# Attention scores over 56 and 59 array rows, two heads side by side in the two halves of TensorE's array

### What is the reference?

```python
x = L0_attn_x                                   # (8, 512, 128) float32
# attention
h = layernorm(x)
q, k, v = (h @ W for W in (Wq, Wk, Wv))         # split in 16 heads of 8
s = einsum('bqhd,bkhd->bhqk', q * 8 ** -0.5, k)
s = where(causal, s, -inf)
o = einsum('bhqk,bkhd->bqhd', softmax(s), v)
x = x + o @ Wo + bo
# experts
h = layernorm(x)
probs = softmax(h @ gate_w.T)
topk_probs, topk_idx = top_k(probs, 2)
hidden = relu(einsum('th,ehf->tef', h, w1) + b1)   # F = 512
all_out = einsum('tef,efh->teh', hidden, w2) + b2
x = x + sum(all_out[topk_idx] * topk_probs)
```

### What was edited?

Seven of the nine pairs of parts are kept, so a head's rows are 7 x 8 = 56, and three more rows hold the parts of its own maximum (59 in all, with K's rows at -1). Two heads of a group lie in partitions 0 to 58 and two in 64 to 122; tasks of a single head go in the order 0, 2, 1, 3. The four diagonal 128-column score blocks of the first query tile, in one bank before, are in two banks of two heads, so a step has 11 + 1 score tasks. The stores write each part once for every product that uses it (7 parts of 128 KB instead of 3), so that a step loads Q and K with four transfers instead of six. The place of a row is written as an integer by the reduction itself, with no cast behind it. Clearing of Q's and K's rows and the rows of -1 by ScalarE (eight and four instructions) become four instructions.

```diff
-PART_ROWS = (0, 64, 32)
-QK_ROWS = 96
-SHIFT0 = 96
+HALVES, HH = 2, GH // 2
+HALF = P // HALVES
+Q_PART = (0, 0, 0, 1, 1, 1, 2)
+K_PART = (0, 1, 2, 0, 1, 2, 0)
+PRODUCTS = len(Q_PART)
+QK_ROWS = PRODUCTS * HD
+ST_ROWS = QK_ROWS + PARTS
...
+TURNS = (0, 2, 1, 3)
 SCORE_TASKS = (
-    [[(3, h, 0)] for h in range(GH)]
-    + [[(2, h, 0)] for h in range(GH)]
-    + [[(0, h, h * P) for h in range(GH)]]
-    + [[(1, h, 0), (1, h + 1, 2 * P)] for h in range(0, GH, 2)]
+    [[(3, h, 0)] for h in TURNS]
+    + [[(2, h, 0)] for h in TURNS]
+    + [[(0, h, 0), (0, h + 1, P)] for h in range(0, GH, HH)]
+    + [[(1, h, 0), (1, h + 1, 2 * P)] for h in range(0, GH, HH)]
 )
 PROB_TASKS = (
-    [[(0, h, 0)] for h in range(GH)]
-    + [[(1, h, 0), (3, h, 3 * P)] for h in range(GH)]
-    + [[(2, h, 0), (2, h + 1, 2 * P)] for h in range(0, GH, 2)]
+    [[(0, h, 0)] for h in TURNS]
+    + [[(1, h, 0), (3, h, 3 * P)] for h in TURNS]
+    + [[(2, h, 0), (2, h + 1, 2 * P)] for h in range(0, GH, HH)]
 )
...
-        Qs = sb("Qs", [P, GROUPS, GH, T], BF16)
-        Ks = sb("Ks", [P, GROUPS, GH, T], BF16)
+        Qs = sb("Qs", [P, GROUPS, HH, T], BF16)
+        Ks = sb("Ks", [P, GROUPS, HH, T], BF16)
...
+        def rows_of(dst, g, half, rows=QK_ROWS):
+            return dst[half * HALF:half * HALF + rows, g, :, :].rearrange("r h t -> r (h t)")
+        def load_k(eng, b, g, halves=range(HALVES)):
+            for half in halves:
+                eng.dma_start(rows_of(Ks, g, half), k_dram[b, :, g * HALVES + half].rearrange("n (d h) t -> n d (h t)", h=HH))\
+                    .then_inc(qk_loaded[g], 16)
...
+        def store_parts(eng, dram, parts, part_of, b, stored):
+            for i in range(PARTS):
+                places = [n for n in range(PRODUCTS) if part_of[n] == i]
+                first, apart = places[0], places[1] - places[0] if len(places) > 1 else 1
+                eng.dma_start(dram[b, first:places[-1] + 1:apart].rearrange("n c r t -> (c r) n t"),
+                              parts[:, b % 2, i, :].unsqueeze(1).to_broadcast([P, len(places), T])).then_inc(stored[b % 2], 16)
...
             def load_shift(s, g):
                 sp.wait_ge(shiftT_copied, s + 1)
-                sp.dma_start(Qs[SHIFT0:SHIFT0 + SHIFTS, g, :, :],
-                             shiftT[:, g % 2, :].unsqueeze(1).to_broadcast([SHIFTS, GH, T])).then_inc(shift_loaded[g], 16)
+                for half in range(HALVES):
+                    r0, r = half * HALF + QK_ROWS, half * PARTS * HH
+                    sp.dma_start(Qs[r0:r0 + PARTS, g, :, :], shiftT[r:r + PARTS * HH, g % 2, :]).then_inc(shift_loaded[g], 16)
...
-            def clear_rows(dst, g):
-                rows = dst[0:QK_ROWS, g, :, :].rearrange("p h t -> p (h t)").bitcast(F32)
-                act.activation(rows, zeros[0:QK_ROWS, 0:1].to_broadcast([QK_ROWS, GH * T // 2]), ACT.Copy).then_inc(rows_cleared, 1)
+            def set_rows(g):
+                rows = Ks[:, g, :, :].rearrange("p h t -> p (h t)")
+                act.activation(rows, zeros[:, 0:1].to_broadcast([P, HH * T]), ACT.Copy, bias=-1.0).then_inc(rows_set, 1)
...
-                    last = pe.matmul(psS[:, bank, c0:c0 + n], Qs[0:QK_ROWS, g, h, j * P:n], Ks[0:QK_ROWS, g, h, 0:n],
-                                     start=True, stop=alone)
+                    r0 = h // HH * HALF
+                    last = pe.matmul(psS[:, bank, c0:c0 + n], Qs[r0:r0 + QK_ROWS, g, h % HH, j * P:n],
+                                     Ks[r0:r0 + QK_ROWS, g, h % HH, 0:n], start=True, stop=alone)
                     if not alone:
                         last = pe.matmul(psS[:, bank, c0 + n - P:c0 + n], identb[:, :], mask_qk[:, :], start=False, stop=True)
...
-                    last = pe.matmul(psT[:, bank, c0:c0 + T - i * P], Ks[0:ST_ROWS, g, h, i * P:(i + 1) * P],
-                                     Qs[0:ST_ROWS, g, h, i * P:T], start=True, stop=s < STEPS - 1)
+                    r0 = h // HH * HALF
+                    last = pe.matmul(psT[:, bank, c0:c0 + T - i * P], Ks[r0:r0 + ST_ROWS, g, h % HH, i * P:(i + 1) * P],
+                                     Qs[r0:r0 + ST_ROWS, g, h % HH, i * P:T], start=True, stop=s < STEPS - 1)
...
-                sc(8)
+                sc(8, 9)
...
-                sc(9)
+                sc(10)
                 probs(s, b, g, 7)
...
-                sc(10)
+                sc(11)
                 probs(s, b, g, 9)
...
-                    dve.wait_ge(place_step, b * 2 + 1)
-                    dve.tensor_reduce(dstf[:, :, :], prod[:, :, :, :], AX_X, ALU.add).then_inc(place_step, 1)
-                if part == 2:
-                    dve.wait_ge(place_step, b * 2 + 2)
-                    dve.tensor_copy(place[:, b, :, :], dstf[:, :, :]).then_inc(placed, 1)
+                    dve.wait_ge(place_step, b + 1)
+                    dve.tensor_reduce(place[:, b, :, :], prod[:, :, :, :], AX_X, ALU.max).then_inc(placed, 1)
```

More of the change, by code:

```diff
@@ L23 @@
 PARTS = 3
-PART_ROWS = (0, 64, 32)
-QK_ROWS = 96
-SHIFT0 = 96
+HALVES, HH = 2, GH // 2
[5 more added lines that the diff above has]
+ST_ROWS = QK_ROWS + PARTS
 SHIFTS = PARTS * GH
-ST_ROWS = SHIFT0 + SHIFTS
 VW = 32
@@ L176, in layer @@
         mask_qk = mask_row[:, T - P:]
-        own = sb("own", [P, GH], BF16)
         zeros, no_root = sb("zeros", [P, 1]), sb("no_root", [P, 1])
@@ L192, in layer @@
         mrest = sb("mrest", [P, 2, CH, GH])
-        mparts = sb("mparts", [P, 2, CH, PARTS, GH], BF16)
+        mparts = sb("mparts", [P, 2, CH, HALVES, PARTS, HH], BF16)
         shiftT = sb("shiftT", [SHIFTS, 2, T], BF16)
@@ L233, in layer @@
         prod = sb("prod", [P, TOPK, CH, E])
-        dstf = sb("dstf", [P, TOPK, CH])
         picks = sb("picks", [P, CH, E], BF16)
@@ L268, in layer @@
         token_y = nc.dram_tensor("token_y", [YROWS, D], F32, kind="Internal").ap()
-        q_dram = nc.dram_tensor("q_parts", [BATCH, PARTS, GROUPS, HD * GH, T], BF16, kind="Internal").ap()
-        k_dram = nc.dram_tensor("k_parts", [BATCH, PARTS, GROUPS, HD * GH, T], BF16, kind="Internal").ap()
+        q_dram = nc.dram_tensor("q_parts", [BATCH, PRODUCTS, GROUPS * HALVES, HD * HH, T], BF16, kind="Internal").ap()
+        k_dram = nc.dram_tensor("k_parts", [BATCH, PRODUCTS, GROUPS * HALVES, HD * HH, T], BF16, kind="Internal").ap()
         psS = ps("psS", [P, RING, 512])
@@ L285, in layer @@
         wperm, consts, const_step = sem("wperm"), sem("consts"), sem("const_step")
-        slots_set, rows_cleared, zeros_set = sem("slots_set"), sem("rows_cleared"), sem("zeros_set")
+        rows_set, zeros_set = sem("rows_set"), sem("zeros_set")
         ln = sem("ln")
@@ L323, in layer @@
         y_scattered = sems("y_scattered", Y_RING)
-        QK_LOADS = 2 * PARTS * 16
-        Q_STORES, K_STORES = 16, 16
+        QK_LOADS = 2 * HALVES * 16
+        SHIFT_LOADS = HALVES * 16
+        Q_STORES, K_STORES = PARTS * 16, PARTS * 16
         TURNED = E + E * FC + 2 * P
[L329 to L337, removed]
-        def load_q(eng, b, g):
-            for a in range(PARTS):
-                eng.dma_start(rows_of(Qs, g, a), q_dram[b, :, g].rearrange("i (d h) t -> d i (h t)", h=GH)).then_inc(qk_loaded[g], 16)
+        def rows_of(dst, g, half, rows=QK_ROWS):
[4 more added lines that the diff above has]
+                    .then_inc(qk_loaded[g], 16)
+        def load_q(eng, b, g):
+            for half in range(HALVES):
+                eng.dma_start(rows_of(Qs, g, half), q_dram[b, :, g * HALVES + half].rearrange("n (d h) t -> n d (h t)", h=HH))\
+                    .then_inc(qk_loaded[g], 16)
+        def store_parts(eng, dram, parts, part_of, b, stored):
[4 more added lines that the diff above has]
+                              parts[:, b % 2, i, :].unsqueeze(1).to_broadcast([P, len(places), T])).then_inc(stored[b % 2], 16)
         def last_results(eng, first):
@@ L391, in store_q @@
                 sp.wait_ge(qsplit_done, b + 1)
-                sp.dma_start(q_dram[b].rearrange("i g r t -> (g r) i t"), qparts[:, u, :, :]).then_inc(q_stored[u], 16)
+                store_parts(sp, q_dram, qparts, Q_PART, b, q_stored)
             def store_k(b):
@@ L396, in store_k @@
                 sp.wait_ge(ksplit_done, b + 1)
-                sp.dma_start(k_dram[b].rearrange("i g r t -> (g r) i t"), kparts[:, u, :, :]).then_inc(k_stored[u], 16)
+                store_parts(sp, k_dram, kparts, K_PART, b, k_stored)
             def load_shift(s, g):
                 sp.wait_ge(shiftT_copied, s + 1)
-                sp.dma_start(Qs[SHIFT0:SHIFT0 + SHIFTS, g, :, :],
-                             shiftT[:, g % 2, :].unsqueeze(1).to_broadcast([SHIFTS, GH, T])).then_inc(shift_loaded[g], 16)
+                for half in range(HALVES):
+                    r0, r = half * HALF + QK_ROWS, half * PARTS * HH
+                    sp.dma_start(Qs[r0:r0 + PARTS, g, :, :], shiftT[r:r + PARTS * HH, g % 2, :]).then_inc(shift_loaded[g], 16)
             store_k(0)
             store_q(0)
```

(76 more changed lines are left out.)

### What did one profiled run look like?

How to read it: one execution, slowest core, us unless ns; L and a number is a source line. 1 busy time by engine, 2 the same in 40 slices (tenths; PEclk the granted TensorE clock), 3 DMA queues, 4 the chain that set the end, 5 groups by cost and what they waited for, 6 DMA issues and landing times.

```text
span 526.9 us, 14330 instructions
## 1 busy us (share of the span) xinstructions
PE 468.9 (89%) x4121; PEld 330.4 (63%) x4121; DVE 416.6 (79%) x1519; ACT 358.0 (68%) x782; POOL 286.2 (54%) x579
## 2 busy tenths in 40 slices
PE   3898999999999999999999999989787789999981
PEld 1644646656545555555565556459677689998971
DVE  6888888998998999899898898875656555557865
ACT  7476777767767876876877858875546457776750
POOL 5513454454666766666667665725555555545532
PEclk9859999999999999999999999999999899999997
DMA  7324233133233233233233325812122222225553
GB/s 226 127 85 132 70 101 105 52 105 100 71 110 114 73 102 115 79 100 111 85 99 117 92 81 172 232 46 64 52 71 78 82 67 74 70 83 176 178 171 101
DMA packets 49453, 54.92 MB, mean 104 GB/s; under 512 B 6563, under 2 KB 41553, under 8 KB 49376
## 3 DMA queue, kind: packets, MB, share of 16 engines
q1 hardware_dynamic: 44736, 45.18, 29.6%
q0 software_dynamic: 4320, 8.47, 4.8%
q10 hardware_dynamic: 320, 0.36, 0.2%
HBM read 34.96 MB, written 17.90 MB: 100 GB/s over the span
## 4 chain that ended last, share of the span: by engine, by line
PE 54%; DVE 26%; ACT 6%; issue 6%; another core or an unknown queue 4%; DMA 3%; POOL 1%; ACTq 1%; POOLq 0%; SPq 0%; DVEq 0%
PE psO L1046 11%; DVE psS L1360 9%; PE psS L1009 8%; PE psT L1208 7%; DVE maxs L1363 6%; PE psM L1219 5%; PE psO L1219 5%; PE psT L1022 4%; PE psS L1208 2%; ACT PT L822 2%; PE psS L1198 2%; PE psS L1012 1%; DVE xn L1289 1%; DVE maxs L1360 1%
## 5 line engine op out<-in xcount | busy, mean ns | idle before, releaser
L822 ACT ACTIVATE PT<-psT 128x512 f32<-128x512 f32 x320 | 172.4, 597 | 70.7 <-PE psO L1046 45.8
L1360 DVE CUSTOM_DVE_ANT_0 psS<-mask_row,psS 128x512 f32<-128x512 bf16 (+1 forms) x232 | 142.8, 624 | 27.5 <-PE psS L1009 27.3
L1009 PE MATMUL psS<-Ks,Qs 96*128 96x128 bf16 (+3 forms) x512 | 134.2, 310 | 11.4 <-DVE maxs L1363 6.4
L598 POOL TENSOR_SCALAR_AFFINE_SELECT PT<-PT 128x512 f32<-128x512 f32 x124 | 76.7, 633 | 70.2 <-ACT PT L822 68.4
L706 POOL DMA_INDIRECT token_y<-Qs,y_row x71 | 70.9, 998 | 75.9 <-DVE Qs L1761 41.8
L1022 PE MATMUL psT<-Qs,Ks 108*128 108x384 bf16 (+3 forms) x512 | 109.0, 299 | 2.8 <-ACT PT L822 2.1
L1009 PEld LDWEIGHTS psS<-Ks,Qs 96*128 96x128 bf16 x512 | 50.6, 99 | 56.3 <-DVE maxs L1363 25.4
L629 POOL DMA_INDIRECT sorted_x<-xn,place x64 | 63.2, 987 | 30.8 <-issue 11.3
L1363 DVE TENSOR_REDUCE maxs<-psS 128x2 f32<-128x512 f32 (+3 forms) x120 | 76.2, 671 | 3.3 <-PE psS L1012 2.6
L1046 PE MATMUL psO<-PT,Vs 128*32 128x512 f32 (+3 forms) x1024 | 75.8, 436 | 0.5 <-ACT PT L822 0.5
L1022 PEld LDWEIGHTS psT<-Qs,Ks 108*128 108x128 bf16 x512 | 44.0, 97 | 30.0 <-ACT PT L822 9.9
(11 more groups left out here) (260 smaller groups left out, 749.8 us busy)
## 6 DMA issues: line engine op xcount, KB each, us to landing
Qs<-q_parts SPq DMA_DIRECT2D x96, 96.0 KB
Ks<-k_parts SPq DMA_DIRECT2D x95, 96.0 KB
xs_t<-sorted_x SPq DMA_DIRECT2D x71, 65.0 KB
w_sb<-in_L_ffn_w SPq DMA_DIRECT2D x16, 256.0 KB
k_parts<-kparts SPq DMA_DIRECT2D x8, 384.0 KB, 3.2
q_parts<-qparts SPq DMA_DIRECT2D x8, 384.0 KB, 3.4
x_all<-in_L_attn_x SPq DMA_DIRECT2D x8, 256.0 KB, 4.9
v_all<-token_y SPq DMA_DIRECT2D x4, 512.0 KB
```

What stands on the lines that cost most here:

```text
L598: pool.affine_select(out=square, in_=square, compare_op=ALU.is_ge, fill=0.0, base=0, pattern=[[0, GH], [1, P]], channel_multiplier=-1).the ...
L822: act.activation(PT[:, n * T:(n + 1) * T], psT[:, bank, :], ACT.Exp).then_inc(prob_done[bank], 1)
L1009: last = pe.matmul(psS[:, bank, c0:c0 + n], Qs[0:QK_ROWS, g, h, j * P:n], Ks[0:QK_ROWS, g, h, 0:n], start=True, stop=alone)
L1360: dve.tensor_tensor_reduce(src, mask_row[:, (CH - 1 - j) * P:], src, 1.0, NEG, ALU.add, ALU.max, maxs[:, par, j, h:h + 1]).then_inc(scores ...
```

### What were the times without the change?

| | before |
|---|---|
| median of 3 runs | 508.55 us |
| the profiled execution, its span | 526.9 us |
| TensorE (PE) busy | 468.9 us, 89% |
| VectorE (DVE) busy | 416.6 us, 79% |
| ScalarE (ACT) busy | 358.0 us, 68% |
| GpSimd (POOL) busy | 286.2 us, 54% |
| chain that ended last | PE 54%, DVE 26%, ACT 6%, issue 6%, DMA 3% |
| loads of Q and K parts | 96 and 95 of 96.0 KB |
| stores of Q and K parts | 8 and 8 of 384.0 KB, 3.4 and 3.2 us to landing |

### What was expected?

TensorE and VectorE were taken to bind together, VectorE alone after the change; about 0.3 us a step over 30 steps (9 us) plus 1 us at the start gave 498 us, range 485 to 514.

### What happened to the run time?

The kernel now needs 13.8% more time.

The changed kernel takes 578.69 us (576.01 to 580.47, 4 runs) against 508.39 us (the three runs of before and a fourth): the ratio is 1.138, with a 95% interval of 1.134 to 1.142. That is 70.3 us more, and outside the range.

What follows compares the result with a forecast made beforehand.

Steps and rivals of the forecast that it cites:

- the term for these changes: Mask products after score products, and 16 turns of array shape a step: put at 0.5 us a step for all.
- the overlap of the two halves: Score and transposed-score products on alternating array halves overlap, taking 1.2 to 1.5 us a step from TensorE.
- The prediction's own unfavourable case: 16 shape changes cost 0.1 to 0.16 us each, bank waits lose the pairing: 0.5 us more a step, 524 us; slower 0.22.
- a gain of 1 us: At the kernel's start, where the chain holds 1.89 us of clearing K rows: 1 us saved.
- VectorE sets the step: In attention steps of about 10 us, VectorE with some 9.2 us of work becomes the limit once TensorE is relieved.
- VectorE's own wait for score products: VectorE's idle time before score products, 0.9 us a step, shrinks by about 0.3 us a step over 30 steps.
- VectorE's small terms: Splitting the four-head maximum adds about 0.15 us a step; dropping the cast of places saves 0.2 us a step.

### Why was the prediction wrong?

The prediction was 498 us, faster with a chance of 0.70, and the kernel takes 578.69 us, 70.3 us more than before.

**The main cause is the change of the array's shape around the mask products.** Each score product of the first two query tiles is followed by a mask product, which adds the causal mask to its diagonal block and takes all 128 rows of the array. With score products of 56 rows, TensorE goes from one shape to the other and back, 16 times a step (a step is four heads of one sequence, some 10 us), and at full clock neighbouring 128-column products start 0.16 us apart where it was 0.06 us. The kernel before, with only its mask products cut to 64 rows so that the shapes differ from the 96-row scores, takes 555.19 us, 46.6 us more, though it computes less. The changed kernel, with the masks cut to the scores' own half of the array, takes 537.23 us, 41.5 us less than with full-height masks. One way the changes of shape make 66% of the loss, the other way 59%.

**The step of the prediction that failed is the term for these changes.** It named them and put 0.5 us a step for all 16, some 0.03 us each. Measured, it is 16 x 0.10 = 1.6 us a step, more than the 1.2 to 1.5 us that the overlap of the two halves was estimated to give. Waits hide a part of it: with the changes alone, 23 steps of the kernel before take 254.53 instead of 229.45 us, 1.1 us more each. The prediction's own unfavourable case used 0.1 to 0.16 us for each change and ended at 524 us: there the price was right, but 16 times the price is 1.6 to 2.6 us a step, and the sum stopped at half a microsecond.

**The start was taken for a gain of 1 us and is a loss of 13.5 us.** The first value product (exponentials times V), from which the steps are counted here, starts at 62.45 instead of 48.96 us. Ahead of it the changed kernel runs 48 mask products, between 28.2 and 60.8 us and all at 1.2 GHz, where a change costs 0.11 us; 96 changes are 10.6 us, by an estimate from these numbers. Changing only the height of the masks in the kernel before gives 62.33 us, so the changes of shape are enough for this loss. A part of it is the clock: with these changes alone TensorE was counted busy for all of the 36 us from 26 to 62 us and had half the clock throughout; in the kernel before the granted clock reached its upper level between 38 and 40 us, in the changed one between 64 and 66 us. The gain was expected from fewer instructions of ScalarE that clear and set rows. They stand in the chain that ended last with 3.78 us for K's rows, where it was 1.89 us, and the first score product starts at 27.69 instead of 26.09 us.

**The clock was left out of the sum.** In the kernel before it stands at 1.00 from the first value product to the end of the attention. In the changed one it is 0.91 over 23 steps and 0.81 over the last ones, and the worst step grew from 11.08 to 16.72 us at a mean clock of 0.72. What brings it down is shown only in part:

- The changes of shape have a hand in it. With them alone in the kernel before, the clock stayed at half from 26 to 62 us, and yet over the 23 steps it was 0.99. With the masks of the changed kernel cut to half height, the step of 16.72 us takes 10.80 us at full clock.
- They are not all of it. The changed kernel with half-height masks, free of the 16 changes, still has 0.915 on average and is 28.6 us slower than before. With all scores, transposed scores and masks of the kernel before on 64 rows, and no overlap, the kernel took 530.20 us, 22.4 us more, and the clock fell in some steps. So half-filled products go with a lower clock; the few changes to full height that remain in both kernels are not separated from this.
- Idle time of TensorE does not explain it by itself. In the worst step TensorE was busy for 2.12 of the 4 us ahead of the fall, but in the last steps the clock also fell after 3.74 busy us in 4, and the kernel before kept the full clock over a stretch with 1.95 busy us in 5. Doubling four of the half-height products of a step, where TensorE idled, left the time at 538.55 us, within the spread of the runs; the mean clock of these runs was 0.924 to 0.937, where three of the four without the doubled products had 0.915 to 0.917.

The Trainium skill says in "TensorE: Matmul & The Clock Gate", Part 1, that a hardware monitor sets the clock by how busy TensorE has been recently. The fall after the stretch with 2.12 busy us in 4 agrees with that; the start with 36 of 36 us counted busy at half clock does not, if busy is what the profile counts. How much of the remaining 29 us is due to half-filled rows and how much to idle time stays open.

**The overlap of the two halves is real, and it is worth little.** Products of different halves start 0.01 us apart. With the heads in plain order, which breaks some of the pairs, the kernel takes 590.38 us (582.67 to 593.34), 11.7 us more than the changed kernel, whose highest run is 580.47 us. With half-height masks TensorE's busy time in four steps fell from 38.3 to 36.4 us, but the steps took 41.21 instead of 40.49 us. That VectorE sets the step once TensorE is relieved was forecast and holds: its maxima end TensorE's waits. What doesn't hold is that VectorE's own wait for score products, 0.9 us a step before, would shrink by 0.3 us. Between 100 and 300 us it waited 17.4 us for them in the kernel before, 33.1 us in the changed one and 27.5 us in the one with half-height masks. In the last of these the weight loads of the score products waited 38.7 us for maxima, where it was 20.1 us before: what TensorE saved it spent waiting.

**VectorE's small terms were right and didn't matter.** The two maxima of two heads take 2 x 418 instead of 685 ns, 0.15 us more a step as forecast. The cast of 875 ns is gone and the integer reduction takes 209 ns.

### What carries over to other kernels?

Before splitting TensorE's array in halves, count the products of another height in between: in this kernel each change cost 0.10 us, as much as 240 columns at full clock (two products of 512 columns start 0.43 us apart), and 16 changes ate more than the pairs were estimated to give. Give such helpers (masks, identities) the same height, or collect them. And ask who takes the results: here VectorE was busy for 9.2 of 10 us already, so faster products mostly bought idle time. Look at the granted clock as well as at busy time: with half-filled products or changes of shape TensorE ran at half clock in stretches in which it was counted busy nearly throughout.

### What was not expected of the hardware?

- A 128-column product starts 0.06 us after its neighbour of the same height and 0.16 us after one of another height, at 2.4 GHz; at 1.2 GHz it is 0.11 and 0.22 us. The added time is about the same at either clock.
- 64 and 96 rows are different shapes in this sense as well: a mask product of 64 rows between scores of 96 rows paid the same (23 steps took 254.5 instead of 229.5 us), while 128 rows between 96 rows paid nothing.
- With TensorE counted busy for 250.9 of 254.5 us in the kernel with 64-row masks between 96-row scores, the clock stayed at 0.99; in the changed kernel with half-height masks, 211.9 of 240.4 us busy, it was 0.94.
- Busy time does not tell the clock. In the start of the first of these two TensorE was counted busy for 36.00 of 36 us at half clock, with 127 products; the kernel before started 129 products in the 22 us from 26 to 48 us, at a mean clock of 0.71.
